# The tail of a gated delta rule in four pieces, with its norm weight folded into the output weight

**Profile.** One profiled execution on the slowest core, in us unless ns is written; L12 is line 12 of the kernel. 1 busy time (PEld: TensorE's weight loads), 2 busy tenths in 40 slices (PEclk: granted clock), 3 DMA queues, 4 the chain that ended last, 5 costly groups with the idle time before them and its releaser, 6 DMA issues. The chain is left out here.

```text
span 3455.0 us, 62037 instructions
## 1 busy us (share of the span) xinstructions
PE 3009.0 (87%) x19821; PEld 1782.9 (52%) x19868; DVE 2156.4 (62%) x4716; ACT 1489.7 (43%) x2370; POOL 1947.5 (56%) x1255
## 2 busy tenths in 40 slices
PE   4799999999998579976999999999999478885678
PEld 2355555555554567752444444444444267775356
DVE  4577777777775552135767767677673666664753
ACT  2466666666664113324444444444443211121423
POOL 2577887778778210003888888888887123333500
PEclk8799999999998789987999999999999789997779
DMA  6655555555541010000000000000000000000200
GB/s 167 172 193 174 184 187 194 177 179 188 191 171 44 2 49 1 0 34 20 20 28 19 28 28 19 28 22 25 28 19 1 8 1 0 0 0 21 58 1 12
DMA packets 147314, 232.75 MB, mean 67 GB/s; under 512 B 15763, under 2 KB 84955, under 8 KB 147228
## 3 DMA queue, kind: packets, MB, share of 16 engines
q1 hardware_dynamic: 147228, 231.65, 20.9%
HBM read 148.08 MB, written 83.52 MB: 67 GB/s over the span
## 5 line engine op out<-in xcount | busy, mean ns | idle before, releaser
L432 POOL TENSOR_TENSOR sb_a_acc<-sb_a_acc,sb_a_PT 128x1024 f32<-128x1024 f32 x256 | 605.4, 2365 | 36.0 <-ACT sb_a_PT L510 28.9
L593 DVE TENSOR_REDUCE sb_a_mx<-ps_a_A 128x1 f32<-128x512 f32 x768 | 506.3, 685 | 96.4 <-PE ps_a_A L752 91.3
L510 ACT ACTIVATE sb_a_PT<-ps_a_SC 128x1024 f32<-128x1024 f32 (+1 forms) x416 | 426.1, 1024 | 314.2 <-PE ps_a_SC L775 277.3
L1649 POOL TENSOR_TENSOR sb_a_acc<-sb_a_acc,sb_a_PT 128x512 f32<-128x512 f32 (+2 forms) x384 | 488.4, 1272 | 38.2 <-ACT sb_a_PT L1741 12.4
L1741 ACT ACTIVATE sb_a_PT<-ps_a_SC 128x1024 f32<-128x1024 f32 (+2 forms) x256 | 234.5, 917 | 559.8 <-PE ps_a_SC L2012 326.1
L2028 PE MATMUL ps_a_PV<-sb_a_PT,sb_a_XN 128*128 128x512 f32 (+2 forms) x896 | 432.7, 599 | 1.6
L1836 DVE TENSOR_REDUCE sb_a_mx<-ps_a_A 128x1 f32<-128x512 f32 x384 | 256.1, 679 | 265.9 <-PE ps_a_A L1987 244.3
L2012 PE MATMUL ps_a_SC<-sb_a_QX,sb_a_XT 128*128 128x512 f32 (+1 forms) x832 | 397.1, 596 | 0.1
L752 PE MATMUL ps_a_A<-sb_a_KS,sb_a_QS 97*128 97x512 bf16 x768 | 301.4, 393 | 24.3 <-DVE sb_a_QS L585 18.4
L786 PE MATMUL ps_a_PV<-sb_a_PT,sb_a_V 128*32 128x256 f32 (+1 forms) x3328 | 268.0, 394 | 5.7 <-ACT sb_a_PT L510 5.4
L775 PE MATMUL ps_a_SC<-sb_a_QS,sb_a_KS 105*128 105x128 bf16 (+1 forms) x3328 | 257.2, 220 | 13.4 <-DVE sb_a_QS L607 13.4
(11 more groups left out here) (530 smaller groups left out, 5920.8 us busy)
## 6 DMA issues: line engine op xcount, KB each, us to landing
sb_a_C<-in_ctx_dram SPq DMA_DIRECT2D x64, 768.0 KB
a_KD<-sb_a_K SPq DMA_DIRECT2D x192, 256.0 KB
sb_a_KS<-a_KD SPq DMA_DIRECT2D x256, 192.0 KB
a_KD<-sb_a_K SPq DMA_DIRECT2D x192, 144.2 KB, 2.6
sb_a_KS<-a_KD SPq DMA_DIRECT2D x256, 108.2 KB
sb_a_QP<-a_QD SPq DMA_DIRECT2D x6, 384.0 KB, 16.2
sb_a_dn<-n_L_ffn_expert_down_dram SPq DMA_DIRECT2D x1, 2048.0 KB
a_QD<-sb_a_PT SPq DMA_DIRECT2D x3, 512.0 KB, 3.2
```

Source lines behind the costliest of these rows:

```text
L432: pool.tensor_tensor(acc[:, :], first[:, :], PT[slot(a, j)][:, :], ALU.add).then_inc(s["acc"], 1)
L510: act.activation(PT[slot(a, j)][0:n, :], SC[(a + j) % 2][0:n, :], ACT.Exp).then_inc(s["exp"], 1)
L593: v.tensor_reduce(mx[:, p, c:c + 1], A[u % 2][:, :], AXX, ALU.max).then_inc(s["am"], 1)
L1649: pool.tensor_tensor(acc[a][0:m, :], first, PT[u % 4][0:m, HQ * i:HQ * i + HQ], ALU.add).then_inc(s["acc"], 1)
```

**Timings so far.**

| what | value |
|---|---|
| time, median of 3 runs | 3457.41 us (3456.06 to 3471.75) |
| the profiled execution's own time | 3456.78 us |
| its span, first to last instruction | 3455.0 us |
| granted TensorE clock, mean of the span | 0.932 |
| first weights issued, stage of the second delta rule | 2692.12 us |
| tail of that stage: first squares to last add | 3142.19 to 3183.37 us |
| granted clock, 3140 to 3167 us | 0.56 |
| TensorE / VectorE / ScalarE / GpSimd busy, 3140 to 3167 us | 2.43 / 17.96 / 0.00 / 13.56 us |
| the same, 3167 to 3183 us | 15.96 / 4.32 / 6.08 / 0.00 us |
| next stage's first norm instruction | 3186.29 us |

**Task.**

```python
o = _gated_delta_rule(q, k, v, beta, gk)
o = o.transpose(0, 2, 1, 3)
g = (xs @ W_g).reshape(b, l, H, DV)
o = o * jax.lax.rsqrt(jnp.mean(o * o, axis=-1, keepdims=True) + EPS) * g_norm_w
o = o * (g * jax.nn.sigmoid(g))
o = o.reshape(b, l, VALUE_DIM)
y = o @ W_so
y = jnp.concatenate([y, jnp.swapaxes(zs, 1, 2)], axis=-1)
return y @ W_out
```

**Modification.** The norm weight is loaded as a column of 96 (twice 48, so for two heads; both halves of 192 need the same column) and multiplied into Wc by ScalarE as it copies Wc out of PSUM; the pass that multiplied it into the gate is gone. One transfer more is waited for at the start of the stage (18 instead of 17). The rest of the tail is cut into four pieces of four tiles, with semaphores of their own; GpSimd's power works on 16 columns at a time. TensorE transposes two tiles into one PSUM bank, ScalarE copies two at a time, and VectorE adds four tiles to x at a time, once TensorE has finished all four.

```diff
     Wo = sb("Wo", [P, 2, D])
     Wc = sb("Wc", [VD // 2, 2, D])
     bb, alog, dtb = (sb(n, [P, H]) for n in ("bb", "alog", "dtb"))
-    gn = sb("gn", [P, DV])
+    gn = sb("gn", [VD // 2, 1])
     ZPf = sb("ZP", [P, 2 * B * GPAD])
     ZP = ZPf[:, :].rearrange("p (i b t) -> p i b t", i=2, b=B)
     XS = sb("XS", [P, 2, NT * P])
...
     vg, ug = two("vg", [P, H, DV]), two("ug", [P, H, DV])
     ldg, beg = two("ldg", [P, H]), two("beg", [P, H])
     OA = ZPf[:, 0:NT * VD].rearrange("p (n c) -> p n c", c=VD)
-    oT = [sb(f"oT{i}", [VD // 2, 2, P]) for i in range(2)]
+    oT = [sb(f"oT{i}", [VD // 2, 4, P]) for i in range(2)]
     core = Core(k, "a4c", ctx, False)
     flat = lambda t: t[:, :, :].rearrange("p a b -> p (a b)")
     Gp, Qp, T1, Wb = core.PP[0][:, 0], core.PP[0][:, 1], core.T1[0], core.W[0]
...
                 sp.dma_start(Wp[:, o:o + w], d["L1_attn_" + n]).then_inc(s["ldw"], 16)
             sp.dma_start(Wso[:, :, :], d["L1_attn_W_so"].rearrange("(a r) m -> r a m", a=2)).then_inc(s["ldw"], 16)
             sp.dma_start(Wo[:, :, :], d["L1_attn_W_out"].rearrange("(a r) m -> r a m", a=2)).then_inc(s["ldw"], 16)
-            for t, n in ((bb, "b_b"), (alog, "A_log"), (dtb, "dt_bias"), (gn, "g_norm_w")):
+            for h in range(2):
+                sp.dma_start(gn[DV * h:DV * h + DV, :], d["L1_attn_g_norm_w"].rearrange("(d a) -> d a", a=1)).then_inc(s["ldw"], 16)
+            for t, n in ((bb, "b_b"), (alog, "A_log"), (dtb, "dt_bias")):
                 sp.dma_start(t[:, :], d["L1_attn_" + n].partition_broadcast(P)).then_inc(s["ldw"], 16)
 
         @block.gpsimd
...
             pool.memset(KP[:, :, :, :, :], 0.0).then_inc(s["kz"], 1)
             with pool.Fori(0, NT // 2) as i:
                 core.parts(pool, s, i)
-            pool.wait_ge(s["o1"], 3)
-            pool.tensor_tensor(t1[:, :, :].rearrange("p n h -> p (n h)"), t1[:, :, :].rearrange("p n h -> p (n h)"),
-                               k.half[:, 0:1].to_broadcast([P, NT * H]), ALU.pow).then_inc(s["o1s"], 1)
+            for c in range(4):
+                t = t1[:, 4 * c:4 * c + 4, :].rearrange("p n h -> p (n h)")
+                pool.wait_ge(s["oe"], c + 1)
+                pool.tensor_tensor(t, t, k.half[:, 0:1].to_broadcast([P, 4 * H]), ALU.pow).then_inc(s["oi"], 1)
 
         @block.scalar
         def _(act):
             act.wait_ge(s["wt"], 1)
             act.activation(flat(WsoT), Sm[:, 0:VD], ACT.Copy).then_inc(s["wc"], 1)
             act.wait_ge(s["wf"], 1)
-            act.activation(flat(Wc), Sm[0:VD // 2, 0:2 * D], ACT.Copy).then_inc(s["wfc"], 1)
+            act.wait_ge(s["ldw"], 16 * 18)
+            act.activation(flat(Wc), Sm[0:VD // 2, 0:2 * D], ACT.Identity, scale=gn[:, :]).then_inc(s["wfc"], 1)
             norm_scalar(k, act, s["n"], [flat(Gp), flat(Qp)])
             for g in range(8):
                 i, c = g // 4, g % 4
...
             with act.Fori(0, NT // 2 - 1) as i:
                 pair(i, True)
             pair(NT // 2 - 1, False)
-            for n in range(NT):
-                act.wait_ge(s["ot"], n + 1)
-                if n >= 2:
-                    act.wait_ge(s["y"], n - 1)
-                act.activation(oT[n % 2][:, :, :], (T1, Wb)[n % 2][0:VD // 2, 0:2, :], ACT.Copy).then_inc(s["otc"], 1)
+            for m in range(NT // 2):
+                act.wait_ge(s["ot"], m + 1)
+                if m >= 2:
+                    act.wait_ge(s["y"], m - 1)
+                act.activation(flat(oT[m % 2]), flat((T1, Wb)[m % 2])[0:VD // 2, :], ACT.Copy).then_inc(s["otc"], 1)
 
         @block.vector
         def _(v):
             norm_vector(k, v, s["n"])
-            v.wait_ge(s["ldw"], 16 * 17)
+            v.wait_ge(s["ldw"], 16 * 18)
             for i in range(2):
                 v.wait_ge(s["xzc"], 4 * i + 4)
                 v.wait_ge(s["pz"], 2)
...
 
             wait(v, s["oc"], NT)
             heads = lambda t: t.rearrange("p n (h c) -> p n h c", c=DV)
-            O4, S4 = heads(OA[:, :, :]), heads(SQ[:, :, :])
-            v.tensor_tensor(SQ[:, :, :], OA[:, :, :], OA[:, :, :], ALU.mult).then_inc(s["o1"], 1)
-            v.wait_ge(s["o1"], 1)
-            v.tensor_reduce(t1[:, :, :], S4, AXX, ALU.add).then_inc(s["o1"], 1)
-            v.wait_ge(s["o1"], 2)
-            v.tensor_scalar(t1[:, :, :], t1[:, :, :], 1.0 / DV, LN_EPS, ALU.mult, ALU.add).then_inc(s["o1"], 1)
-            v.tensor_tensor(S4, heads(PR[:, :, GO:GO + VD]), gn[:, :].unsqueeze(1).unsqueeze(1).to_broadcast([P, NT, H, DV]), ALU.mult)\
-             .then_inc(s["o1"], 1)
-            v.wait_ge(s["o1"], 4)
-            v.tensor_tensor(OA[:, :, :], OA[:, :, :], SQ[:, :, :], ALU.mult).then_inc(s["o1"], 1)
-            v.wait_ge(s["o1"], 5)
-            v.wait_ge(s["o1s"], 1)
-            v.tensor_tensor(O4, O4, t1[:, :, :].unsqueeze(3).to_broadcast([P, NT, H, DV]), ALU.mult).then_inc(s["o1"], 1)
-            for n in range(NT):
-                v.wait_ge(s["y"], n + 1)
-                v.tensor_tensor(k.x[:, n, :], k.x[:, n, :], (Gp, Qp)[n % 2][:, 0, :], ALU.add).then_inc(s["x"], 1)
-            v.wait_ge(s["x"], NT)
+            part = lambda c: slice(4 * c, 4 * c + 4)
+
+            def powers(c):
+
+                r = part(c)
+                v.tensor_tensor(SQ[:, r, :], OA[:, r, :], OA[:, r, :], ALU.mult).then_inc(s["o2"], 1)
+                v.wait_ge(s["o2"], c + 1)
+                v.tensor_reduce(t1[:, r, :], heads(SQ[:, r, :]), AXX, ALU.add).then_inc(s["or"], 1)
+                v.wait_ge(s["or"], c + 1)
+                v.tensor_scalar(t1[:, r, :], t1[:, r, :], 1.0 / DV, LN_EPS, ALU.mult, ALU.add).then_inc(s["oe"], 1)
+                v.tensor_tensor(OA[:, r, :], OA[:, r, :], PR[:, r, GO:GO + VD], ALU.mult).then_inc(s["og"], 1)
+
+            def scaled(c):
+
+                r = part(c)
+                v.wait_ge(s["og"], c + 1)
+                v.wait_ge(s["oi"], c + 1)
+                v.tensor_tensor(heads(OA[:, r, :]), heads(OA[:, r, :]), t1[:, r, :].unsqueeze(3).to_broadcast([P, 4, H, DV]), ALU.mult)\
+                 .then_inc(s["of"], 1)
+
+            def added(c):
+
+                v.wait_ge(s["y"], 2 * c + 2)
+                xs = k.x[:, part(c), :]
+                v.tensor_tensor(xs, xs, (Gp, Qp)[c % 2][:, :, :], ALU.add).then_inc(s["x"], 1)
+
+            powers(0)
+            powers(1)
+            scaled(0)
+            powers(2)
+            scaled(1)
+            powers(3)
+            scaled(2)
+            added(0)
+            scaled(3)
+            for c in range(1, 4):
+                added(c)
+            v.wait_ge(s["x"], 4)
 
         @block.tensor
         def _(pe):
-            pe.wait_ge(s["ldw"], 16 * 17)
+            pe.wait_ge(s["ldw"], 16 * 18)
             for i in range(2):
                 mm = pe.transpose(Sm[:, 96 * i:96 * i + 96], Wso[:, i, :], k.ident[0:96, 0:96])
             mm.then_inc(s["wt"], 1)
...
             with pe.Fori(0, NT // 2 - 1) as i:
                 pair(i, True)
             pair(NT // 2 - 1, False)
-            pe.wait_ge(s["o1"], 6)
             wait(pe, s["oc"], NT)
 
-            def turned(n):
-                if n >= 2:
-                    pe.wait_ge(s["otc"], n - 1)
-                for i in range(2):
-                    mm = pe.transpose((T1, Wb)[n % 2][0:96, i, :], OA[:, n, 96 * i:96 * i + 96], k.ident[:, :])
+            def turned(m):
+                pe.wait_ge(s["of"], m // 2 + 1)
+                if m >= 2:
+                    pe.wait_ge(s["otc"], m - 1)
+                for j in range(4):
+                    n, i = 2 * m + j // 2, j % 2
+                    mm = pe.transpose((T1, Wb)[m % 2][0:96, j, :], OA[:, n, 96 * i:96 * i + 96], k.ident[:, :])
                 mm.then_inc(s["ot"], 1)
 
             turned(0)
             pe.wait_ge(s["sl1"], 1)
-            for n in range(NT):
-                if n + 1 < NT:
-                    turned(n + 1)
-                pe.wait_ge(s["otc"], n + 1)
-                if n >= 2:
-                    pe.wait_ge(s["x"], n - 1)
-                y = (Gp, Qp)[n % 2][:, 0, :]
-                for i in range(2):
-                    pe.matmul(y, oT[n % 2][:, i, :], Wc[:, i, :], start=(i == 0), stop=False)
-                pe.matmul(y, XS[:, 1, P * n:P * n + P], Wo[:, 1, :], start=False, stop=True).then_inc(s["y"], 1)
+            for m in range(NT // 2):
+                if m + 1 < NT // 2:
+                    turned(m + 1)
+                pe.wait_ge(s["otc"], m + 1)
+                if m >= 4:
+                    pe.wait_ge(s["x"], m // 2 - 1)
+                for n in (2 * m, 2 * m + 1):
+                    y = (Gp, Qp)[m // 2 % 2][:, n % 4, :]
+                    for i in range(2):
+                        pe.matmul(y, oT[m % 2][:, 2 * (n % 2) + i, :], Wc[:, i, :], start=(i == 0), stop=False)
+                    mm = pe.matmul(y, XS[:, 1, P * n:P * n + P], Wo[:, 1, :], start=False, stop=True)
+                mm.then_inc(s["y"], 1)
     ctx.close()
 
 
```

(2 more changed lines are left out.)

**After the run.** The edit hardly moved the run time (-0.45%).

The changed kernel takes 3443.76 us (median of 8 runs, 3438.85 to 3452.95) against 3458.93 us before (median of 8, 3453.13 to 3471.75): 15.2 us less, a ratio of 0.9955 with an interval of 0.9939 to 0.997. That is inside the range of 3437 to 3448 and, as forecast most likely, a gain of just under 0.5% (the interval reaches from 0.3 to 0.6%). The profiled execution took 3438.85 us, with a span of 3437.1 us at a mean granted clock of 0.934.

The account below looks back on a forecast made before the run. The prediction took the 41.2 us tail as bound by engines working one after another; pieces would overlap them, ending it at 25.5 us. Sum: 3457.4 - 15.7 + 0.5 = 3442.2 us, range 3437 to 3448.

Parts of the forecast that it names:

- One pass less gains nothing by itself: Tail of the second delta rule: dropping the 3.36 us norm-weight multiplication, hidden under GpSimd's 13.56 us power, is no gain alone.
- three passes a piece: Tail, VectorE: each piece of 768 elements needs 3.05 us for its three passes and 0.98 us for its scaling.
- The times of the pieces: Tail: scaled pieces stand at 7.1, 11.1, 15.1 and about 17.2 us, the fourth behind its 2.90 us power.
- What TensorE needs after the last piece: Tail: about six tiles of projection and four of transposing remain, 5 to 9 us by clock, then 0.9 for the last add.
- The way to end slower: TensorE stays at 1.2 GHz, in-order transposes undo the overlap, tail 41 us, column loads 1.5 us late: 3459 us; chance 0.02.
- The load that was added: Start of the stage: first transposes wait for the last weight loads, with one load more, costing about 0.5 us.

**Why the prediction was right in sum and off in several terms.**

**The main cause.** The change makes the program 15.2 us faster (3458.93 to 3443.76 us, ratio 0.9955, 0.9939 to 0.997) because TensorE's transposes and projections of the tail start 7.0 us after its first squares instead of 24.1 and run under the norm. Their own time hardly changed (16.2 us busy against 16.7), so the tail shrank from 41.2 to 23.9 us. With the pieces kept but TensorE held back until all were scaled, the tail took 35.8 us and the program was 5.8 us faster than before. So 5.4 of the tail's 17.3 us come from the shorter norm, with the power of GpSimd under VectorE's passes: the norm took 17.5 us instead of 24.1, but TensorE's part 18.2 instead of 17.0, as its clock came back later. The other 11.9 come from TensorE's part running under the norm: it starts 10.6 us earlier and takes 1.3 us less. Of the 17.3 us, 2.5 are lost again in the next stage. That leaves 14.8, close to the 15.2 of the medians and within their interval.

**One pass less gains nothing by itself: right.** The prediction held the multiplication by the norm weight to lie under GpSimd's power of 13.56 us. With nothing changed but the weight's place (and the one load more that it needs), VectorE's idle time before the last scaling rose from 7.09 to 10.48 us and the program took 1.0003 of the time before (0.9991 to 1.0016).

**But the fold has its worth in the pieces, which the prediction did not price separately.** Its sum counted three passes a piece. With the fourth pass put back, the tail took 27.8 us instead of 23.9: once the power is hidden, VectorE sets the pace at which pieces reach TensorE. TensorE then started 1.95 us later and stood idle 1.03 us for the third piece; 0.9 us more was its clock, which was lower over the first 5 us (0.54 against 0.69).

**The times of the pieces: right for three, and right for the fourth by two errors that cancel.** Forecast were scaled pieces at 7.1, 11.1, 15.1 and 17.2 us after the first squares; they ended at 6.8, 10.7, 14.5 and 17.4. A pass of 768 elements took 0.95 us against 3.36 for 3072, so four short ones cost 3.8. Passes with no wait between them started 0.86 to 0.90 us apart, so VectorE was ahead of the forecast, by 0.6 us at the third piece. The power of sixteen columns, priced at 2.90 us from another stage's norm, took 3.54 in the fourth piece and held the last scaling up for 1.37 us. The two nearly made up for each other there.

The Trainium skill's page "VectorE: DVE Perf Modes", section on the TRN2 errata, gives fp32 tensor_tensor as (N + 151) / 0.96 nanoseconds and says that many small tiles pay the fixed part each time. By that rule the two passes would take 0.957 and 3.357 us, an estimate; the trace agrees, with 0.94 to 0.97 and 3.35 to 3.36.

**What TensorE needs after the last piece: mis-sized.** The prediction gave the matmuls left behind the fourth scaling, with the last add, 6 to 10 us, from a clock lowered while TensorE idled, and so put the tail's end at 25.5 us, 8.3 us behind the fourth scaling. It took 6.5 us, and the tail ended at 23.9. The clock was indeed low at first (0.50 until TensorE's start), but by the time of the fourth scaling it was full: 0.85 on average over the 10.4 us before, and 1.00 after. TensorE was never idle from its start on, so the end was set by that start and sixteen tiles of work, not by the fourth scaling as the prediction had it. The two lay close together: the transposes of the third piece started 0.1 us behind its scaling, those of the fourth 0.6 us. This term hid 1.6 us of gain.

**The way to end slower: did not come.** The prediction gave 0.02 to a tail of 41 us, with TensorE at 1.2 GHz throughout and its in-order transposes holding up projections that were ready. TensorE's granted clock was 1.00 from 3.5 us behind its start to the last add, and it never waited. The second half of that mechanism does exist: without the fold, the transposes of the third piece stood 1.03 us ahead of projections whose operand ScalarE had finished 0.7 us before that wait began.

**The load that was added, 0.5 us: not seen at the end.** The stage's first transposes did come later: 11.60 to 11.87 us after the stage's first norm instruction in three traces of the changed kernel, 11.22 and 11.43 in two of the kernel before. But from that norm instruction to the tail's first squares the kernel before took 450.0 and 448.3 us in two traces, and the changed one 449.4, 450.2 and 450.2 in three. A cost of half a microsecond can't be told in this scatter, and none is shown.

**The next stage: missed.** The prediction had no term for the time behind the tail and so took it to keep its length. In three traces of the changed kernel it took 274.18 to 274.21 us, in two of the kernel before 271.63 and 271.65. The stage runs alike for 38 us behind the last add; in the 10 us that follow, the granted clock is 0.52 instead of 0.81, so its projections run at 1.2 GHz for longer, and the rest starts 2.1 us later, which grows to 2.5. Later stretches count too: with TensorE held back in the tail, the clock rose later still, but was full from 111 to 117 us behind the last add, where it was 0.72 in the changed kernel, and the remainder took only 272.41 us. That no other program part changed does not mean that its clock stays: in each of the four kernels that were traced beside the changed one the stretch had a length of its own. The clock as the cause is read from these traces; no run changed it alone.

The total, 3442.2 us forecast and 3443.8 measured, is therefore closer than its terms, and that is luck: 1.6 us too little gain in the tail and 0.5 us too much cost of the load stand against the 2.5 us of the next stage. The gain itself came out as forecast, 15.2 us; the 1.6 us between the totals is the kernel before, whose median was 3457.4 us over the three runs that the forecast started from and 3458.9 over eight.

**What to carry to other kernels.**

Where engines take turns over a whole array, look first at how long the last engine in the row idles before its first piece: starting it earlier was worth more here (11.9 us) than everything that shortened the work ahead of it (5.4 us). A pass hidden under a slower engine is free until that engine is cut into pieces, so judge such a saving in the new order of the work, not in the old (3.9 us and 0 here). When TensorE's idle and busy stretches are moved, allow a few microseconds either way for the clock in the stretch behind it, and compare several traces of each kernel before laying them to chance.

**What was not expected of the hardware.**

The moment at which TensorE's clock rises again repeated from one execution of a kernel to the next, also in executions whose tails began 10 us apart: the changed kernel's tail started at 3139.02, 3149.38 and 3149.58 us, and the stretch behind it took 274.18, 274.20 and 274.21 us. The Trainium skill's page "TensorE: Matmul & The Clock Gate", section "What's actually happening", says that the number of matmuls which run at the lower clock varies from run to run of the same kernel. These five traces of two kernels do not show that for this stretch; the measurements show a number that belongs to the kernel, to within 0.03 us. Why it is so stays open.

GpSimd's power costs by the column, with little fixed part: 64 columns took 13.56 us, and sixteen took 2.97 to 3.54 us in the tail, so four of them (13.55 us busy) cost no more than the one. Why the first took less than the others stays open. Cutting the power up was free; cutting up a pass of VectorE cost 0.44 us of busy time (four of 0.95 against one of 3.36).
